# Both attentions: a round's row maxima in one run behind the mixing

## What was changed

The call of `beside` behind the scores is taken out. The one behind the mixing stays, and issues all that both issued. The order of the list is unchanged, and so is VectorE's program.

```diff
                         mm.then_inc(scores, 1)
-                    beside(SLOTS * i + 2)
                     if i > 0:
                         mix(i - 1)
                     beside(SLOTS * i + 4)
                 mix(NU - 1)
```

## The program it belongs to

```python
# first attention: 1024 queries, 1024 keys, 16 heads of 8
attn = jnp.einsum('bqhd,bkhd->bhqk', qf, kf)
attn = jax.nn.softmax(attn, axis=-1)
z = jnp.einsum('bhqk,bkhd->bqhd', attn, vf)
...
# second attention: causal, keys and values shared by the heads
att = jnp.einsum('bthd,bsd->bhts', q, k) * scale
att = jnp.where(causal[None, None], att, -jnp.inf)
att = jax.nn.softmax(att, axis=-1)
y = jnp.einsum('bhts,bsd->bthd', att, v)
```

## Baseline

| | us |
|---|---|
| time, median of 3 runs (1415.0 to 1430.1) | 1415.71 |
| the profiled execution's own time | 1417.39 |
| its span, core 3, the slowest (cores 1409.4 to 1415.6) | 1415.6 |
| PE busy | 1291.4 (91%) |
| DVE busy | 1133.8 (80%) |
| ACT busy | 924.1 (65%) |
| maxima on VectorE (L683), 352 of them | 214.2 |
| maxima's matmuls on TensorE (L472) | 120.6 |

### One profiled run, no edit

How to read it: one execution, slowest core, us unless ns; L and a number is a source line. 1 busy time by engine, 2 the same in 40 slices (tenths; PEclk the granted TensorE clock), 3 DMA queues, 4 the chain that set the end, 5 groups by cost and what they waited for, 6 DMA issues and landing times. The chain is left out here.

```text
span 1415.6 us, 32302 instructions; the slowest of 8 cores (1409.4 to 1415.6 us)
## 1 busy us (share of the span) xinstructions
PE 1291.4 (91%) x12233; PEld 873.7 (62%) x12233; DVE 1133.8 (80%) x1834; ACT 924.1 (65%) x1597; POOL 882.1 (62%) x457
## 2 busy tenths in 40 slices
PE   7999998568999999999999999999999997899944
PEld 5433333246777777777777777777777775444422
DVE  3988884288999999999999999999999983466236
ACT  3466667357877788877777777778877772224512
POOL 3235220288998999889988998899888870100012
PEclk8599999879999999999999999999999998569965
DMA  2000000334453445444545454445444431100000
GB/s 62 16 9 17 10 10 2 94 101 98 102 123 91 103 95 127 94 106 106 129 102 105 99 123 92 98 96 129 93 87 91 91 91 31 32 11 10 2 2 7
DMA packets 228793, 102.09 MB, mean 72 GB/s; under 512 B 210672, under 2 KB 213616, under 8 KB 228512
## 3 DMA queue, kind: packets, MB, share of 16 engines
q1 hardware_dynamic: 228448, 99.43, 30.7%
q0 software_dynamic: 192, 0.59, 0.1%
HBM read 71.41 MB, written 25.56 MB: 69 GB/s over the span
## 5 line engine op out<-in xcount | busy, mean ns | idle before, releaser
L1612 POOL TENSOR_TENSOR lt_rn<-lt_ssg,lt_mhalf 128x16 f32<-128x16 f32 x96 | 278.2, 2903 | 35.8 <-DVE lt_ssg L1712 33.2
L1620 POOL TENSOR_TENSOR lw_rot_c<-lw_qn,lt_tab_g 128x1024 f32<-128x1024 f32 x96 | 266.3, 2774 | 0.0
L683 DVE TENSOR_REDUCE att_row_max<-att_pM 128x1 f32<-128x512 f32 (+1 forms) x352 | 214.2, 658 | 54.2 <-PE att_pM L472 30.2
L610 ACT ACTIVATE att_PT<-att_pS 128x1024 f32<-128x1024 f32 (+3 forms) x192 | 166.8, 916 | 93.0 <-PE att_pS L557 52.2
L1730 DVE TENSOR_TENSOR lt_rot_s<-lw_qn,lt_tab_g 128x512 f32<-128x512 f32 x192 | 193.6, 1049 | 3.6
L632 POOL CAST att_shift_parts<-att_shift 16x128 fp32r<-16x128 f32 x12 | 3.4, 280 | 252.1 <-DVE att_shift L693 252.1
L1277 PE MATMUL lt_pP<-lw_w_hi,lt_x_hi 128*128 128x512 f32 x288 | 146.7, 509 | 11.8 <-DVE lw_w_lo L1677 7.4
L1719 DVE TENSOR_TENSOR lw_qn<-lt_raw,lt_rn 128x1024 f32<-128x1024 f32 x96 | 155.2, 1617 | 0.7 <-POOL lt_rn L1612 0.7
L1636 POOL TENSOR_TENSOR lt_rot_s<-lt_rot_s,lw_rot_c 128x1024 f32<-128x1024 f32 x48 | 140.4, 2926 | 7.4 <-DVE lt_rot_s L1730 0.6
L1704 DVE TENSOR_REDUCE lt_ss<-lt_sq 128x8 f32<-128x512 f32 x192 | 128.2, 668 | 10.4 <-ACT lt_sq L1469 8.9
L472 PE MATMUL att_pM<-att_KS,att_QX 128*128 128x512 f32 (+1 forms) x296 | 120.6, 477 | 4.3 <-DVE att_row_max L683 3.0
(11 more groups left out here) (294 smaller groups left out, 2712.1 us busy)
## 6 DMA issues: line engine op xcount, KB each, us to landing
lw_v_blk<-lt_v SPq DMA_DIRECT2D x384, 128.0 KB, 4.3
lt_v<-lt_v_sb SPq DMA_DIRECT2D x48, 512.0 KB, 5.0
lw_stage<-l_wqkv SPq DMA_DIRECT2D x30, 256.0 KB, 3.4
lw_w_o<-l_wo SPq DMA_DIRECT2D x6, 512.0 KB, 5.3
att_QX<-att_QS SPq DMA_DIRECT2D x40, 64.0 KB, 2.0
lw_w<-l_w SPq DMA_DIRECT2D x6, 341.0 KB, 5.1
lw_w<-l_w SPq DMA_DIRECT2D x6, 192.0 KB, 5.6
lw_qn<-l_wqkv SPq DMA_DIRECT2D x4, 256.0 KB, 3.9
```

Of the source, the lines that this page charges most:

```text
L610: act.activation(PT[:, (2 * i + h) % 4, :, c0:CH], pS[h][:, :, c0:CH], ACT.Exp).then_inc(exps, 1)
L683: dve.tensor_reduce(row_max[:, j * QSLOT + qt, kh:kh + 1], bank[:, 0:width], AX.X, ALU.max).then_inc(slot_read, 1)
L1612: pool.tensor_tensor(rn[:, side], ssg[:, side], mhalf[:, :].to_broadcast([P, LH]), ALU.pow).then_inc(rn_ready, 1)
L1620: pool.tensor_tensor(rot_c[:, side], qn[:, side], bcast_mid(tab_g[:, 0, side, :], LH), ALU.mult).then_inc(rot_c_ready, 1)
```

## Timing with the edit

Change in run time: +1.4%.

The changed kernel took 1444.96 us (median of 4 runs, 1435.14 to 1532.95) against 1415.36 us before (median of 4 runs of the same series). The ratio is 1.0142, with a 95% interval of 1.009 to 1.0194: the change makes the kernel slower.

A forecast was written before the change was run, and what follows sets the result against it. TensorE in program order and VectorE were taken to pace each other in the first attention; +16 us there, less about 1 us in the second, gave net +15 us and 1431 us, range 1413 to 1444.

The forecast's parts named there:

- The round of the first attention: First attention, TensorE: fourth maximum about 1.3 us after the first, then 0.36, 0.44 and 0.99; 3.1 us against 2.75.
- the fourth maximum with the switch to the scores: First attention, end of the run of maxima: the last maximum plus the tile switch takes 0.36 us, an estimate.
- The way it named to a faster kernel: Both attentions: switch costs 0.24 us, fourth maximum waits little, every round sheds some; 1405 us, no separate chance given.
- That VectorE drains three banks and then starves: First attention: during scores and mixing VectorE reduces the three filled banks, then idles; no separate size given.
- the two engines pace each other: First attention, kernel before: TensorE in program order and VectorE set the round together, 2.75 us with 2.48 of reductions.
- 54 rounds times 0.3 us = 16 us: First attention: maxima fill about 54 rounds, each growing by 0.3 us, so +16 us.
- The second attention gives back about 1 us for a saved switch: Second attention: three maxima a round fit the banks, and one switch between full and tiled matmuls fewer returns about 1 us.
- Predicted time 1431 us, slower: Whole kernel: net +15 us, range 1413 to 1444; chance 0.50 of slower by over 1%, 0.43 within 1%, 0.07 faster.

## Looking back

### Why the prediction was right, and where its sizes were off

**The main cause.** In the first attention four row maxima were put into one run while only three PSUM banks hold them. The fourth matmul must wait until VectorE has reduced the first bank, and the scores and mixing, which stand behind it in TensorE's program, wait too. The fourth maximum starts 1.28 us after the first. At the 0.23 us from one maximum to the next that a run of three shows, it would start after 0.69, so the wait is 0.59 us; one run in place of two saves a switch of 0.2 us; the difference is the 0.39 us by which a round grew, from 2.75 to 3.14 us. Up to the end of its last step with maxima the first attention lost 18.9 us by it on core 3, whose whole span grew by 16.6 us. It is shown three ways. With one of the four maxima put back behind the scores the kernel takes 1.0008 times the time before, and a step 23.8 to 23.9 us, as before. With the same run of four behind the scores instead, steps take 26.8 to 26.9 us, as in the changed kernel (26.7 to 26.8). With reductions of half the width in the changed kernel a step falls to 24.7 us, though none of TensorE's instructions changed.

**The round of the first attention: right, with one small term short.** The prediction put the fourth maximum 1.3 us behind the first, by 0.53 us until the first bank is filled, 0.62 for its reduction and a signal of 0.1 to 0.2. The trace has 1.28, with 0.13 for the signal. It put the fourth maximum with the switch to the scores at 0.36 (0.42 measured), the scores at 0.44 (0.44) and the mixing at 0.99 (1.00). The sum was 3.1 us; measured is 3.14 against 2.75 us. The way it named to a faster kernel, 1405 us with a fourth maximum that does not wait for long, did not come about.

**That VectorE drains three banks and then starves: right.** Its idle time ahead of the maxima went from 0.32 to 0.70 us a round. It is worth being exact on what it means, though. VectorE's starving is the same 0.38 us seen from the other side, and not a second cost: in the kernel before, a reduction of half the width shortens a step only from 23.9 to 23.6 us, so VectorE hardly paced it, where the prediction had the two engines pace each other. What binds in the changed kernel is the handover of one bank in the middle of a run.

**54 rounds times 0.3 us = 16 us: mechanism right, size too small.** Core 3 lost 20.0 us in the first attention, 1.1 of them in the last step, where no maximum is left and the granted clock was lower than before. The other 18.9 us are 0.35 us for each of about 54 rounds (a round that holds nothing but four maxima beside its scores and mixing grew by 0.39). The mis-sized term is the growth of a round: 3.1 - 2.75 is 0.35, and it was rounded down to 0.3.

**The second attention gives back about 1 us for a saved switch: wrong.** Core 3 lost 0.6 us there. No switch was saved: in the trace of the last three steps TensorE goes from full to narrow tiles 50 times before and 50 times after. Ahead of the maxima behind the scores there stands the causal mask's matmul, 128x128 like the maxima, and a maximum follows it at once. The kernel before, then after, in the second attention:

```profile
1287.20 0.28 PE L561 MATMUL att_pS<-att_mask,att_ident_b 128*128 128x128 bf16 x2
1287.30 0.36 PE L472 MATMUL att_pM<-att_KS,att_QX 128*128 128x256 f32 x1
```

```profile
1303.70 0.28 PE L561 MATMUL att_pS<-att_mask,att_ident_b 128*128 128x128 bf16 x2
1303.92 1.07 PE L545 MATMUL att_pZ<-att_PT,att_VS 128*32 128x512 f32 x8
```

From the masks to a maximum it is 0.10 us, from the masks to the mixing, whose tiles are 128x32, 0.22. Before, a round had two switches from full to narrow tiles behind the masks: maxima to mixing and maxima to scores. After, it has masks to mixing and maxima to scores: two again. With the run of maxima behind the scores switches are really saved, since the mixing and then the scores follow the maxima with no full tiles between the two: 39 changes from full to narrow, and that kernel's three steps of the second attention take 23.5, 19.9 and 17.3 us, 1.7 us less than before. On top of it, the last step's scores wait longer for the rows that carry the last maxima. Waits of TensorE in the second attention (engine, line, releaser: us in total, times, longest), before and then after:

```profile
PE att_pS L557 <- DMA att_QX<-att_shift_parts: 0.4, 1, 0.4
```

```profile
PE att_pS L557 <- DMA att_QX<-att_shift_parts: 1.3, 1, 1.3
```

On cores 3 and 7 the last step is 18.0 us instead of 17.0; on cores 2 and 6, where the granted clock also fell behind that gap (0.67 from 1355 to 1365 us on core 6), 20.4 to 20.5 us. The two steps ahead of it changed by +0.3 and -0.7 us on core 3. Why the second of them got shorter with as many switches as before (20 and 20) stays open.

**Predicted time 1431 us, slower.** Direction right, and the range of 1413 to 1444 holds what the ratio gives, 1.0142 x 1415.36 = 1435 us, while the plain median of 1444.96 us lies just past it. What the prediction had no term for is the pair of cores at a lower clock: 10 us more on cores 6 and 7 in two of the three runs that took 1435 to 1445 us; in the third, at 1435.14 us, no core has less than 0.93. Is this clock a consequence of the change? The runs speak against it, without proving it. In 30 runs of the kernel before on another occasion, four show the same picture by mean clock and time, two neighbouring cores at a mean clock of 0.911 to 0.922 and 11 to 20 us longer than the rest (1426.49 to 1433.82 us). So does one of ten runs of the kernel with three maxima behind the mixing and one behind the scores (1430.02 us), and one of eleven of the kernel before with short reductions (1423.66 us). And the kernel with all four maxima behind the scores, whose TensorE is about as idle as that of the changed one (busy 71.6 to 71.8 of 80 us; 71.2 in the changed one), had none in its six runs from 1431.58 to 1432.0 us. So I take some +17 to +20 us, 1.2% to 1.4%, as the change's own, and the rest of the 29.6 us between the medians as chance; with three such runs that share stays open.

### What to carry to other kernels

When a producer and a consumer share n buffers, look at runs of more than n hand-offs. With three banks here a run of three cost nothing beside its own time, with the banks drained while other work ran. The fourth hand-off could not start before one fill, one drain and one signal after the first (0.53 + 0.62 + 0.13 us), and all that stood behind it in program order waited too. Splitting the run so that each part fits the banks, 2 and 2 or 3 and 1, hid the wait; other numbers of banks were not tried. Before counting a "switch" saved between kinds of matmul, read from the timeline which matmul really stands next to the group that moves; a small mask matmul of the full shape was enough to make the saving vanish.

### What the runs showed of the hardware

- A switch of TensorE from full tiles to 32-row or 32-column tiles costs about 0.2 us: a single maximum takes 0.43 us up to the next kind of matmul, a pair 0.66, a run of three 0.89, which is 0.23 for each and 0.2 for the switch. The Trainium skill, "TensorEngine Tiling (Array Packing)", "Key Properties", says that changing the tiling mode drains the engine; from full to narrow tiles the trace agrees, with its 0.2 us. Leaving the mixing (128x32 tiles) costs the same for maxima (full tiles) and for scores (32x128 tiles): the mixing takes 0.99 to 1.00 us whatever follows, about 0.45 for its first four matmuls and 0.55 for its last four. Whether a part of that is a switch, the traces do not tell.
- The granted clock can sit at 0.81, between the two levels of 1.2 and 2.4 GHz, for over 100 us: core 6 did from about 65 to 182 us, with a round of 3.50 us instead of 3.14. The Trainium skill, "TensorE: Matmul & The Clock Gate", "Part 1: The HAM clock gate", describes a peak-current limit of 13/16 (0.8125) of the clock that takes a whole die. The value agrees; the extent doesn't in this run, where cores 6 and 7 were at 0.81 and cores 4 and 5 of the same die at 1.00 from 80 to 120 us of their spans, so here the measurement decides: it was a pair of cores.
- Three banks of maxima, four of scores and one of the mixing's result are all the PSUM the attention has. The Trainium skill, "PSUM — Partial Sum Buffer", "Specifications (TRN2)", gives eight banks of 512 FP32 values to a partition. A fourth bank for the maxima, the direct cure for the run of four, was therefore not tried.
